# A dense projection stage placed beside a sort, and the one-hots behind it split over two engines

## The diff under test

The dense stage moves into the first stage. The first sort works in acc, the area of the sums, so that kh is free for the keys; acc is cleared in the third stage instead of the first. ScalarE does the layer norm's sums (Identity and Square with accumulated outputs), its normalisation, the ReLU and all three copies out of PSUM; VectorE only makes the inverse roots, ten times for five tiles each. TensorE's dense work is put between the sort's own: six halves of a tile among the masks that are counted, the rest of the first 26 tiles ahead of the first transpose of the keys, the others behind the transposes, three or one at a time. In the third stage VectorE makes 79 of the 110 one-hot groups, and ScalarE 31, each by eight Square instructions on 128 x 128 and one Relu on 128 x 1024, as relu(1 - (i - j)^2). GpSimd clears acc there.

```diff
--- before.py
+++ after.py
...
+    first, second = SortRoom(acc[:, 0:12 * KEYS]), SortRoom(kh[:, 0:12 * KEYS])
...
+    scale_q = 1.0 / float(np.sqrt(DH))
+    BATCH, XBATCHES = 5, 4
+    AHEAD = 14
+    IN_MASKS, IN_MERGES = (24, 28, 32, 36, 40, 44), 26
...
+    def dense_inverse(dve, c, b):
+        at = slice(b * BATCH, (b + 1) * BATCH)
+        dve.wait_ge(std_ready, b + 1)
+        c.then(nc.vector.reciprocal(d_rsd[:, at], d_sd[:, at]))
+        nc.vector.tensor_tensor(d_shift[:, at], d_mean[:, at], d_rsd[:, at], ALU.mult).then_inc(inverse_made, 1)
...
+    def dense_scalar(act):
+        def mean(t):
+            b = t // BATCH
+            if t % BATCH == 0:
+                act.wait_ge(ring[b], landed(-1))
+            if t >= 2:
+                act.wait_ge(a_ready, t - 1)
+            s.activation(junk[t % 2], x_of(t), ACT.Identity, scale=-1.0 / D, accum_out=d_mean[:, t:t + 1]).then_inc(a_ready, 1)
+        def variance(t):
+            act.wait_ge(a_ready, t + 1)
+            if t >= 2:
+                act.wait_ge(var_ready, t - 1)
+            s.activation(junk[2 + t % 2], x_of(t), ACT.Square, bias=d_mean[:, t:t + 1],
+                         accum_out=d_var[:, t:t + 1]).then_inc(var_ready, 1)
+            if t % BATCH == BATCH - 1:
+                at = slice(t + 1 - BATCH, t + 1)
+                act.wait_ge(var_ready, t + 1)
+                s.activation(d_sd[:, at], d_var[:, at], ACT.Sqrt, bias=eps, scale=1.0 / D).then_inc(std_ready, 1)
+        def normal(t):
+            if t % BATCH == 0:
+                act.wait_ge(inverse_made, t // BATCH + 1)
+            if t >= 3:
+                act.wait_ge(turn_ps, t - 2)
+            s.activation(d_nb[t % 3], x_of(t), ACT.Identity, bias=d_shift[:, t:t + 1],
+                         scale=d_rsd[:, t:t + 1]).then_inc(norm_ready, 1)
+        def hidden(t):
+            act.wait_ge(turn_ps, t + 1)
+            if t >= 2:
+                act.wait_ge(proj_ps, t - 1)
+            s.activation(d_ht[t % 2], psum[:, 6, 0:D], ACT.Relu).then_inc(ht_ready, 1)
+        def keep(t):
+            act.wait_ge(qv_ps, t + 1)
+            if t >= 3:
+                act.wait_ge(qv_stored[t % 3], 16 * (t // 3))
+            s.mul(d_qv[t % 3][:, 0:D], psum[:, 4 + t % 2, 0:D], scale_q)
+            s.copy(heads_of(d_qv[t % 3][:, D:]), by_head(psum[:, 4 + t % 2, D:2 * D])).then_inc(b_ready, 1)
+            act.wait_ge(proj_ps, t + 1)
+            s.copy(kh3[:, t:t + 1, 0:D].rearrange("p a f -> p (a f)"), psum[:, 7, 0:D]).then_inc(key_sb, 1)
+        for q in range(3):
+            s.copy(ends_of(d_qv[q][:, D:]), ones[:, 0:HEADS])
+        for t in range(AHEAD):
+            mean(t)
+        for t in range(AHEAD - 1):
+            variance(t)
+        normal(0)
+        normal(1)
+        hidden(0)
+        for t in range(TILES):
+            if t + AHEAD < TILES:
+                mean(t + AHEAD)
+            if t + AHEAD - 1 < TILES:
+                variance(t + AHEAD - 1)
+            if t + 2 < TILES:
+                normal(t + 2)
+            if t + 1 < TILES:
+                hidden(t + 1)
+            keep(t)
+            yield t
+    def dense_tensor(pe):
+        def turn_normal(t):
+            pe.wait_ge(norm_ready, t + 1)
+            if t >= 1:
+                pe.wait_ge(ht_ready, t)
+            for k in range(2):
+                mm = nc.tensor.transpose(psum[:, 6, k * P:(k + 1) * P], d_nb[t % 3][:, k * P:(k + 1) * P], ident[:, :])
+            mm.then_inc(turn_ps, 1)
+        def product(to, t, at, size):
+            for k in range(2):
+                nc.tensor.matmul(to, d_ht[t % 2][:, k * P:(k + 1) * P], w0_rows[:, k * W0 + at:k * W0 + at + size],
+                                 start=k == 0, stop=False)
+            return nc.tensor.matmul(to, ones16, brow[:, at:at + size], start=False, stop=True)
+        pe.wait_ge(weights_sem, 16)
+        pe.wait_ge(bias_split, 10)
+        turn_normal(0)
+        yield -1
+        for t in range(TILES):
+            pe.wait_ge(ht_ready, t + 1)
+            if t >= 2:
+                pe.wait_ge(b_ready, t - 1)
+            product(psum[:, 4 + t % 2, :], t, 0, 2 * D).then_inc(qv_ps, 1)
+            yield t
+            if t + 1 < TILES:
+                turn_normal(t + 1)
+            if t >= 1:
+                pe.wait_ge(key_sb, t)
+            product(psum[:, 7, 0:D], t, 2 * D, D).then_inc(proj_ps, 1)
+            yield t
+    def tiles_behind(m, half):
+        return 3 if half else int(m >= 2)
...
     def const_sync(sp):
-        for to, name in ((u_dst, "dst"), (u_src, "src"), (u_typ, "typ")):
+        for to, name in ((first.u_dst, "dst"), (first.u_src, "src"), (first.u_typ, "typ")):
             sp.dma_start(to, a[name].rearrange("p c -> (p c)").rearrange("(r k) -> r k", k=KEYS)).then_inc(loaded, 16)
-        sp.dma_start(bias_rest, a["b0"].to_broadcast([3, W0])).then_inc(bias_in, 16)
-        sp.wait_ge(pads_ready, 1)
-        sp.dma_start(keys_i[0][EROWS:P, :], pads.rearrange("r b j -> r (b j)")).then_inc(pads_in, 16)
+        sp.dma_start(bias_rest, a["b0"].to_broadcast([3, W0])).then_inc(loaded, 16)
+        sp.dma_start(w0_rows.rearrange("p (k n) -> p k n", k=2), kmajor(a["w0"], 2)).then_inc(weights_sem, 16)
+        for t in range(TILES):
+            dense_store(sp, t)
+            if t == 4:
+                sp.wait_ge(pads_ready, 1)
+                sp.dma_start(first.keys_i[0][EROWS:P, :], first.pads.rearrange("r b j -> r (b j)")).then_inc(pads_in, 16)
         sp.wait_ge(pads_in, 16)
...
+            v.tensor_scalar(first.mask[t % MASKS], first.tile1_b, float(t + 1), None, ALU.is_equal).then_inc(mask_ready, 1)
+            if t in (18, 30):
+                dense_inverse(dve, c, (18, 30).index(t))
...
+        dense_inverse(dve, c, 2)
...
+                merge(c, first.keys[1 - at], first.keys[at], d, flip=d == 1 << (k - 1))
                 at = 1 - at
+                merged += 1
+                if merged in INVERSE_AT:
+                    dense_inverse(dve, c, 3 + INVERSE_AT.index(merged))
...
     def const_scalar(act):
+        act.wait_ge(consts, CONSTS)
+        dense = dense_scalar(act)
+        for _ in range(IN_MERGES):
+            next(dense)
         for m in range(PHASES):
             for half, d in enumerate((1 << m, KEYS // 2)):
+                if half:
+                    for _ in range(tiles_behind(m, 0)):
+                        next(dense)
+                elif m:
+                    for _ in range(tiles_behind(m - 1, 1)):
+                        next(dense)
                 act.wait_ge(cols_turned, 2 * m + half + 1)
-                nc.scalar.copy(upper(half, d), blocks(ps_cols(half), d)[:, :, 1]).then_inc(upper_kept, 1)
-    SORTED = (sum(range(1, FIRST_K + 1)) + sum(range(FIRST_K + 1, LAST_K + 1)) + PHASES) % 2
+                nc.scalar.copy(first.upper(half, d), blocks(ps_cols(half), d)[:, :, 1]).then_inc(upper_kept, 1)
+        for _ in dense:
+            pass
...
     def const_tensor(pe):
         t = nc.tensor
         pe.wait_ge(consts, CONSTS)
+        dense = dense_tensor(pe)
         for n in range(TILES - 1):
             pe.wait_ge(mask_ready, n + 1)
             for b in range(PBLK):
-                mm = t.matmul(psum[:, 4, n:n + 1], mask[n % MASKS][:, b * P:(b + 1) * P], one_b[0:EROWS],
+                mm = t.matmul(psum[:, 0, n:n + 1], first.mask[n % MASKS][:, b * P:(b + 1) * P], one_b[0:EROWS],
                               start=b == 0, stop=b == PBLK - 1)
             mm.then_inc(mask_used, 1)
+            if n in IN_MASKS:
+                next(dense)
         pe.wait_ge(cnt_ready, 1)
         by_row = tcount.rearrange("p (r b) -> p r b", b=PBLK)
         for b in range(PBLK):
-            mm = t.matmul(psum[0:PROWS, 5, b:b + 1], by_row[:, :, b], ones[:, 0:1], start=True, stop=True)
+            mm = t.matmul(psum[0:PROWS, 1, b:b + 1], by_row[:, :, b], ones[:, 0:1], start=True, stop=True)
         mm.then_inc(pads_ps, 1)
+        for _ in range(1 + 2 * IN_MERGES - len(IN_MASKS)):
+            next(dense)
         at = sum(range(1, FIRST_K + 1)) % 2
         for m in range(PHASES):
             for half, stages in enumerate((1, m + 1)):
                 at = (at + stages) % 2
                 pe.wait_ge(cols_ready, 2 * m + half + 1)
                 for b in range(PBLK):
-                    mm = t.transpose(ps_cols(half)[:, b * P:(b + 1) * P], keys[at][:, b * P:(b + 1) * P], ident[:, :])
+                    mm = t.transpose(ps_cols(half)[:, b * P:(b + 1) * P], first.keys[at][:, b * P:(b + 1) * P], ident[:, :])
                 mm.then_inc(cols_turned, 1)
+                for _ in range(2 * tiles_behind(m, half)):
+                    next(dense, None)
             at = (at + FIRST_K) % 2
+        assert next(dense, None) is None
...
+    HOTS, ACT_HOTS = 6, 2
+    hot_made, hots_out = sem("hot_made"), [sem(f"hots_out{b}") for b in range(HOTS)]
+    act_hot_made, act_hots_out = sem("act_hot_made"), [sem(f"act_hots_out{b}") for b in range(ACT_HOTS)]
```

(205 more changed lines are left out.)

278 lines of the change are left out of this document (76 added, 202 removed).

## The computation

```python
h = jnp.maximum(_layernorm(x, axis=-1), 0.0)      # (6250, 256)
q = (x @ Wq + bq).reshape(n, HEADS, DIM_OUT)      # inside the layer, x is h
k = (x @ Wk + bk).reshape(n, HEADS, DIM_OUT)
v = (x @ Wv + bv).reshape(n, HEADS, DIM_OUT)
scores = jnp.einsum('ehd,ehd->eh', q[src], k[dst]) / jnp.sqrt(jnp.asarray(DIM_OUT, dtype=x.dtype))
# softmax over the edges of each dst, then
out = jax.ops.segment_sum(v[src] * p[:, :, None], dst, num_segments=n)
```

## Baseline

| | |
|---|---|
| time, median of 3 runs | 7999.66 us (7998.22 to 8001.1) |
| profiled execution: time, span | 8002.94 us, 8000.8 us |
| busy in the span: PE, DVE, ACT, POOL | 6209.1, 5207.9, 1233.4, 4531.4 us |
| DMA over the span | 127 GB/s |
| last DVE instruction of the sort begins | 309.28 us |
| first instructions of the dense stage begin: ACT, DVE | 335.09, 339.89 us |
| last DVE instruction of the dense stage begins | 581.48 us |
| first DVE instruction of the attention begins | 584.96 us |

### One profiled run, no edit

The page is one execution under the profiler, slowest core; times in us unless marked ns, Lnnn a source line. Parts: engine busy times, 40 slices in busy tenths (PEclk is TensorE's granted clock), DMA queues, the critical chain, the costliest instruction groups (busy, mean ns, idle before and its releaser), DMA issues. The chain is left out here.

```text
span 8000.8 us, 83305 instructions
## 1 busy us (share of the span) xinstructions
PE 6209.1 (78%) x23966; PEld 3653.4 (46%) x23966; DVE 5207.9 (65%) x11418; ACT 1233.4 (15%) x2942; POOL 4531.4 (57%) x4616
## 2 busy tenths in 40 slices
PE   1378999999647777788888799978888768777773
PEld 1136666666433333344444444433333345555552
DVE  8788898989866666644444444444444477777777
ACT  0022222222200000000000055500000032222221
POOL 1005555555367777777777611177777546666660
PEclk9999999999866666688898799965655589999997
DMA  0156666666633333354444544433333444444453
GB/s 8 62 206 174 176 176 177 176 177 176 172 113 97 96 99 98 100 125 132 131 132 129 131 159 158 160 109 101 102 101 102 106 146 114 115 114 116 115 112 97
DMA packets 451658, 1018.40 MB, mean 127 GB/s; under 512 B 122952, under 2 KB 212486, under 8 KB 444573
## 3 DMA queue, kind: packets, MB, share of 16 engines
q0 software_dynamic: 240960, 702.53, 32.9%
q1 hardware_dynamic: 210269, 310.65, 11.9%
HBM read 851.98 MB, written 160.61 MB: 127 GB/s over the span
## 5 line engine op out<-in xcount | busy, mean ns | idle before, releaser
L809 PE MATMUL psum<-rows,oh 128*128 128x257 f32 (+1 forms) x5280 | 2401.7, 569 | 690.2 <-DMA rows<-h_tab,src_i 206.1
L809 PEld LDWEIGHTS psum<-rows,oh 128*128 128x128 f32 x5280 | 1162.4, 261 | 1877.7 <-issue 1066.3
L732 POOL DMA_INDIRECT rows<-qv_tab,src_i x880 | 845.9, 961 | 1220.4 <-SPq L2748 547.9
L818 DVE TENSOR_TENSOR acc<-acc,psum 128x257 f32 (+1 forms) x1760 | 741.6, 421 | 1105.9 <-PE psum L809 981.7
L1303 POOL DMA_INDIRECT rows<-xh_tab,src_i x880 | 865.4, 983 | 580.2 <-PE psum L1383 268.9
L751 POOL DMA_INDIRECT rows<-h_tab,src_i x880 | 908.6, 1032 | 291.2 <-issue 244.3
L751 POOL DMA_INDIRECT rows<-hw_tab,rel_i x880 | 874.0, 993 | 283.7 <-issue 267.7
L751 POOL DMA_INDIRECT rows<-h_tab,wts x880 | 873.8, 993 | 268.1 <-issue 250.1
L818 DVE TENSOR_TENSOR kh<-kh,psum 128x257 f32 x880 | 370.9, 421 | 639.2 <-PE psum L809 604.4
L1383 PE MATMUL psum<-rows,oh 128*128 128x272 f32 x1760 | 602.8, 460 | 196.2 <-issue 193.8
L786 PE MATMUL psum<-rows,oh 128*128 128x264 f32 x1760 | 510.4, 403 | 72.9 <-issue 72.9
(11 more groups left out here) (413 smaller groups left out, 8525.0 us busy)
## 6 DMA issues: line engine op xcount, KB each, us to landing
wts<-hots SPq DMA_DIRECT2D x220, 256.0 KB
hw_tab<-acc SPq DMA_DIRECT2D x50, 1024.0 KB, 4.1
rows<-part_tab SPq DMA_DIRECT2D x50, 512.0 KB, 5.6
hots<-oh SPq DMA_DIRECT2D x74, 256.0 KB, 2.7
rows<-qv_tab,src_i POOLq DMA_INDIRECT x880, 3.5
rows<-h_tab,src_i POOLq DMA_INDIRECT x880, 2.8
rows<-h_tab,wts POOLq DMA_INDIRECT x880, 2.8
rows<-hw_tab,rel_i POOLq DMA_INDIRECT x880, 2.8
```

What stands on the lines that cost most here:

```text
L732: nc.gpsimd.indirect_dma_start(rows[:, b, 0:width], None, table, bass.IndirectOffsetOnAxis(index, 0)).then_inc(ring[b], 16)
L809: mm = nc.tensor.matmul(slot_bank(n, plan), oh[:, n % RING // GROUP, n % GROUP], row, start=True, stop=True)
L818: nc.vector.tensor_tensor(to, to, slot_bank(n, plan), ALU.add).then_inc(acc_done, 1)
```

## Expected

VectorE alone was taken to pace the sort; VectorE and ScalarE, ending together, the one-hots (98 us with the drain). Terms: -152 + 14 + 2 = -136 us, giving 7864 us, range 7838 to 7905.

## Measured

Change in run time: -1.8%.

The changed kernel takes 7857.45 us (median; 7856.35 to 7862.45), the kernel before in the same sessions 8000.65 us: 143 us less, a ratio of 0.982 with a 95% interval of [0.981, 0.9831]. The profiled execution's span is 7850.0 us.

A forecast was written before the change was run, and what follows sets the result against it.

The forecast's parts named there:

- What was forecast to leave: 152 us: Third stage: the dense chain leaves its some 250 us, only the one-hots stay, 98 us with the drain; 152 us removed.
- ScalarE's share of the one-hots: Third stage: ScalarE's 31 groups at about 3 us each, by a 382 ns copy of 128x256, end together with VectorE's.
- bound for the stores: Third stage: all 110 stores, 28.8 MB, at an estimated 345 GB/s when full, take 84 us.
- What was forecast to come back in the sort: 14 us: Sort: late keys' turn, ten small inverses, a later store of the pads and waits among the masks add 14 us.
- a first transpose 0 to 12 us late: Sort: about 23 dense tiles at 3.5 to 4 us, from about 55 us, delay the keys' turn by 0 to 12 us.
- Slower by stores one at a time: Third stage: 110 stores one at a time at 2.7 us take 297 us, kernel about 8060 us; slower had chance 0.04.
- A cooler start of the attention (2 us): Start of the attention, after the one-hots: a cooler start adds 2 us.

## Afterwards

### Why the prediction was right, and which of its terms were off

The prediction was 7864 us with a range of 7838 to 7905; measured were 7857.45 us. The direction, the cause and the sum were right (-136 us forecast, -143 us measured), but two terms were off by about 12 and 15 us in opposite directions and cancelled each other. That the total came so close is in that part luck.

**The main cause is that the dense chain now runs beside the sort.** The sort is bound by VectorE, and TensorE and ScalarE stood idle through most of it: in the first 74 us of merges TensorE went from 0 to 73.88 us busy, while VectorE's 139 merges of the commonest form kept their 692 ns. The third stage fell from 249.9 to 109.8 us, and the sort ended at 309.0 us where it had ended at 310.1 us. With the same dense instructions put behind the sort, in the same stage, the kernel took 8034.13 us: 177 us more than the changed kernel, and 34 us more than the kernel before. So the dense chain takes 189 us in the trace where it is uncovered, and lengthens the sort by some 10 us where it is beside it. What no run shows is how much the move of the layer norm and the copies to ScalarE would have given with the chain left in the third stage beside the one-hots. An estimate from two runs is that the stage would have fallen to the chain's 189 us, since VectorE alone needs 127 us for the one-hots; by it up to 60 of the 140 us could be had without the sort.

**The split of the one-hots over two engines is the smaller part.** With all 110 groups on VectorE the kernel took 7875.91 us; the stage took 127.1 us, so of the 140.1 us that the stage lost, 123 went with the dense chain, and the split is worth 17 once the chain is gone.

**What was forecast to leave: 152 us; what left: 140 us.** The step that was mis-sized is ScalarE's share of the one-hots. The prediction took about 3 us for a group, from a 382 ns copy of 128x256, and let both engines end together at 98 us. A group took 3.43 us, and 31 of them 106.3 us; ScalarE began 0.8 us into the stage, and the last store and the stage's end took 2.8 us: 109.8 us. VectorE's 79 groups needed only about 91 us, and it waited for ScalarE by way of the stores, which leave in the order of the groups. The Squares read the node number of each edge as a column of biases, and one of 128x128 took 386 ns, as long as a copy of twice the size out of PSUM. The Trainium skill, "ScalarE: Activation LUTs", section "What ACT_TABLE_LOAD costs", gives 280 ns and 0.833 ns an element for an instruction with a bias of one value per partition, and an overlap of 93 ns between neighbours. The trace agrees: an estimate by these figures is 387 ns for one and 2.44 us for eight, and measured were 386 ns and 2.43 us. The forecast's bound for the stores was a little off as well: 195 GB/s at a DMA share of 0.55 make some 355 GB/s and 81 us, not 345 GB/s and 84 us; nothing hung on it, since ScalarE set the stage's length.

**What was forecast to come back in the sort: 14 us; what came back: -1 us.** The single costs were there. Measured against the run with the dense stage behind the sort, where the sort ended at 299.4 us, the dense work beside it costs 9.6 us: 9.4 us in which the masks waited for TensorE's first half tiles, 5.6 us for the pads, which were stored later (8.2 us of waiting in place of 2.6), some 3 us of inverse roots, and 9.3 us back from shorter waits for the transposed keys (29.9 us in place of 39.2), about 9 us together. The forecast's 14 us had the keys 0 to 12 us late at their first transpose and no gain from shorter ones. The larger miss is the start of the sum: it put at nothing what the old sort itself lost, and took its 310 us for VectorE's bare work. In the old sort one mask stood still for 11.73 us beside GpSimd's clearing of the sums. The kernel before with nothing but this memset moved behind the masks ended its sort at 298.8 us, 11.3 us earlier. The change moved the memset too, into the one-hot stage, where VectorE's instructions don't stop for it (the longest of its one-hot groups took 1.23 us), and the 11 us paid for the dense work.

**The keys turned in time.** Feared was a first transpose 0 to 12 us late, behind some 23 dense tiles at 3.5 to 4 us. At a granted clock of 1.00 a tile took TensorE 3.67 us, the 26th left TensorE at 141.9 us, and the keys were ready for it at about 143.3 us. Nothing was lost, with about 1.4 us to spare. But the keys themselves came 5.5 us later than before the change (137.8 us), for the later pads and the inverse roots; at their old time they would have waited some 4 us, an estimate from these times.

**Slower by stores one at a time** was the way named for the other side (297 us for 110 stores). The stores overlapped: the stage moved 266 GB/s, and where VectorE alone made the groups it never waited for one.

**A cooler start of the attention (2 us)** can't be seen. From the start of the attention to the end of the span the traces of the three kernels with the moved dense stage take 7403 to 7407 us, that of the kernel before 7416 us, and that of the kernel before with only its memset moved 7407 us: a spread larger than the term, in stages that were not changed.

### What to carry to other kernels

A stage that one engine bounds is room for a stage that needs the others: count what each engine does in that stretch, and put the other stage's instructions between its own in an order in which they fit, so that no turn of the bound engine waits behind them. When work is split over two engines, time one unit on each in the form that it will have, down to where its operands lie; a copy of the same size is not the same instruction. And before a stage's length is taken as its engine's bare work, look at the longest of each group of instructions, not only at the mean: a mask of 11.7 us among 49 of 0.4 us was a wait that the list of waits doesn't show.

### What the hardware showed that was not expected

- GpSimd can stop VectorE without any semaphore. One tensor_scalar mask from bf16 to bf16 took 11.73 us beside an 11.52 us memset of GpSimd; with the memset elsewhere the longest took 1.85 us. Merges (tensor_tensor) beside the same memset kept 0.69 us. The Trainium skill, "SBUF — State Buffer", section "Who interferes with whom", says that a VectorE instruction in a mode that uses two ports excludes GpSimd for the whole instruction and the other way round, and that an instruction with two inputs in SBUF isn't held up by a GpSimd instruction that only writes. The traces agree with the second, and with the first as far as GpSimd holds up VectorE; in which mode the mask ran, and that VectorE holds up GpSimd, no run here shows.
- The masks seem to lose time beside GpSimd's splitting of the bias too. In the changed kernel 19 masks took 13.73 us while GpSimd was at that until 23.96 us, and the next 12 took 4.20 us. With the kernel before and only the memset moved, GpSimd was done with it at 26.2 us, and from 28 us on 13 masks went through in 4 us where 7 had before. At the faster pace all 49 would need some 17 us in place of 24, an estimate; no run moved the splitting alone.
- TensorE's work just ahead changes what a transpose takes; with the dense tiles moved behind the sort, the transposes of the keys went from 343 back to 427 ns each. Eight transposes of the keys took 1.97 us where TensorE had idled since the last ones, and 1.09 us at 143.3 us of the changed kernel, 1.5 us after a dense tile. The granted clock read 1.00 (2.4 GHz) from 64 to 313 us of the kernel before as well, though TensorE did nothing in it until 137.5 us, so it doesn't show this difference; in the one-hot stage of the changed kernel, with TensorE idle, it read 0.50 (1.2 GHz). The Trainium skill, "TensorE: Matmul & The Clock Gate", section "What's actually happening", names these two levels for an idle and a busy TensorE; the durations agree with it, the granted clock of the first stage doesn't.
- The first dense tiles, among the masks, were slow too: four passes of 128x512 took 3.76 us at 29.7 us, 3.47 us at 38.3 us, 1.96 us at 45.1 us, 3.11 us at 56.1 us and 1.98 us at 60.9 us, though the granted clock read 1.00 from 28 to 48 us. Of the masks' 9.4 us of waiting for TensorE, 8.6 fall behind slow passes (3.76 and 3.47 us, and 1.92 us for four of 128x256 that later took 1.03). Why they were slow stays open.
